# A mask carried as a 65th field, and four changes of order in a recommender tower

## The edit

It has five parts.

- The mask becomes a 65th column of each sample in `bd`, written once; G has 65 fields, the last being the sum of h1. The mask product and the two copies of its result go.
- The rows of the third group are selected after quad 10 in place of 11, its products begin at slot 14 in place of 15, and the split of W1's chunk 2 moves from slot 14 to 16.
- The first half of layer 2 is done in two blocks of 32 fields, one after quad 123 and one after the last quad, in place of 11 fields after each quad from 122 on.
- The first group's contractions 11 to 15 use W0's two halves one after the other (two products each); DVE adds the halves at slot 6, for the later groups.
- The seventh G product moves from slot 123 to 124.

```diff
+FG = F + 1
-LOW_AT = [1, 3, 14, 18, 20, 7, 9, 11]
+LOW_AT = [1, 3, 16, 18, 20, 7, 9, 11]
-BASE_AT = [None, 2, 11]
-W0_SUM_AT = 8
+BASE_AT = [None, 2, 10]
+W0_SUM_SLOT = 6
-HEAD = [None, 4, -1, 5, 0]
+HEAD = [None, 4, -2, 5, 0]
-G_SLOT = [15] * (TILES - 1) + [11]
+G_SLOT = [15] * (TILES - 1) + [12]
-L2_FROM = 122
-L2_STEP = 11
+L2_AT = 123
...
-        gbuf = sb("gbuf", [P, F, S])
+        gbuf = sb("gbuf", [P, FG, S])
-        bd_hi = sb("bd_hi", [P, 2, TS // 2, F], F32R)
+        bd_hi = sb("bd_hi", [P, 2, TS // 2, FG], F32R)
+        h1sum = gbuf[:, F, :]
... (GpSimd, once)
+            for out, op in ((bd_hi, ALU.mult), (bd_lo, ALU.subtract)):
+                both = half_mask[:].unsqueeze(1).to_broadcast([P, 2, TS // 2])
+                nc.gpsimd.tensor_tensor(out[:, :, :, F], both, both, op).then_inc(bd_ready, 1)
... (ACT)
-                    copy(h1sum[:, 0:S - TS], small[:, 0:S - TS], h1sum_part)
-            copy(h1sum[:, S - TS:], sum_last, h2sum_ready)
... (DVE)
-                if n == W0_SUM_AT:
-                    w0_add(2)
                 product(0, n)
...
+                if s == W0_SUM_SLOT:
+                    dve.wait_ge(z_used, NT0)
+                    w0_add(2)
... (PE, contract)
+                if g == 0 and n in range(*W0_PARTS[2]):
+                    nc.tensor.matmul(out, w0[:, n, :], moving, start=first, stop=False)
+                    nc.tensor.matmul(out, w0b_sb[:, n - 1, :], moving, start=False, stop=last).then_inc(z_used, 1)
+                    return
... (PE, g_product)
-                nc.tensor.matmul(sum_last if t == TILES - 1 else small[:, t * TS:(t + 1) * TS], h1[:, t % 2, :], mask_sb[:], start=True, stop=True).then_inc(g_ready, 1)
... (PE, slots)
-                for i in L2_FIELDS.get(s, ()):
-                    if i == 0:
-                        l2_free()
-                    layer2(0, i)
+                if s == L2_AT:
+                    l2_free()
+                    for i in range(L2_SECOND):
+                        layer2(0, i)
-            for i in L2_LATE:
+            for i in range(L2_SECOND, F):
                 layer2(0, i)
```

More of the change, by code:

```diff
@@ L178 @@
     CHUNKS_AT.setdefault(min(k for k in range(WHOLE_QUADS, 2 * QUADS) if k % QUADS * QUAD // CH == c), []).append(c)
-L2_FIELDS = {s: range(min(F, (s - L2_FROM) * L2_STEP), min(F, (s - L2_FROM + 1) * L2_STEP)) for s in range(L2_FROM, SLOTS)}
-L2_LATE = range(min(F, max(0, SLOTS - L2_FROM) * L2_STEP), F)
 W2_SLOT, W2_STEP, W2_LATE = 24, 5, 7
@@ L225, in tower @@
         ones = sb("ones", [1, S])
-        mask_sb = sb("mask_sb", [P, TS])
         half_mask = sb("half_mask", [P, TS // 2])
@@ L243, in tower @@
         xs_lo = sb("xs_lo", [P, TILES, F], F32R)
-        bd_hi = sb("bd_hi", [P, 2, TS // 2, F], F32R)
-        bd_lo = sb("bd_lo", [P, 2, TS // 2, F], F32R)
+        bd_hi = sb("bd_hi", [P, 2, TS // 2, FG], F32R)
+        bd_lo = sb("bd_lo", [P, 2, TS // 2, FG], F32R)
         acc_d = sb("acc_d", [P, 2, QUAD * N])
@@ L252, in tower @@
         h0sum = sb("h0sum", [P, S])
-        h1sum = sb("h1sum", [P, S])
         h0_whole = sb("h0_whole", [P, P])
@@ L314, in tower @@
         h2turned = sem("h2turned")
-        h1sum_part = sem("h1sum_part")
         h2sum_ready = sem("h2sum_ready")
@@ L342, in tower @@
         select_a, select_b = select[:, 0, :], select[:, 1, :]
-        g_halves = [gx[:, 0:TS // 2 * F], small[:, 512 - TS // 2 * F:]]
+        g_halves = [gx[:, 0:TS // 2 * FG], small[:, 512 - TS // 2 * FG:]]
         l2_out = [l0bank[:, 0:N], l0bank[:, N:2 * N]]
-        g_last = [yq[:, bank, 0:TS // 2 * F] for bank in G_LAST_BANK]
+        g_last = [yq[:, bank, 0:TS // 2 * FG] for bank in G_LAST_BANK]
+        h1sum = gbuf[:, F, :]
         lin1_out = [gx[:, 0:S]] + [yq[:, bank, 0:S] for bank in LIN1_BANK[1:]]
         h2_out, lin2_out, y_out_bank = l0bank[:, 2 * N:2 * N + S], small[:, 512 - P:], yq[0:1, G_LAST_BANK[1], 0:S]
-        sum_last = yq[:, G_LAST_BANK[0], 512 - TS:]
         dense_rows = [slice(m * BLOCK, m * BLOCK + D) for m in range(H1 // P)]
@@ L433, in _ @@
                 if c == 0:
-                    sp.dma_start(mask_sb[:], mask).then_inc(masks_in, 16)
-                    sp.dma_start(half_mask[:], mask2).then_inc(masks_in, 16)
+                    sp.dma_start(half_mask[0:F, :], mask[0:F, 0:TS // 2]).then_inc(masks_in, 16)
+                    sp.dma_start(half_mask[F:P, :], mask2[F:P, :]).then_inc(masks_in, 16)
             def bring_base(g):
@@ L485, in block_diagonal @@
                 if t >= 2:
-                    pool.wait_ge(g_ready, t - 1)
+                    pool.wait_ge(g_ready, 2 * (t - 1))
                 pool.wait_ge(xs_lo_ready, g + 1)
                 for out, in_ in ((bd_hi, xs_hi), (bd_lo, xs_lo)):
-                    nc.gpsimd.tensor_tensor(out[:, t % 2], in_[:, t:t + 1, :].bitcast(F32).to_broadcast([P, TS // 2, F]),
+                    nc.gpsimd.tensor_tensor(out[:, t % 2, :, 0:F], in_[:, t:t + 1, :].bitcast(F32).to_broadcast([P, TS // 2, F]),
                                             half_mask[:].unsqueeze(2).to_broadcast([P, TS // 2, F]), ALU.mult).then_inc(bd_ready, 1)
@@ L589, in g_out @@
             def g_out(t):
-                act.wait_ge(g_ready, t + 1)
+                act.wait_ge(g_ready, 2 * (t + 1))
                 for half in range(2):
                     s0 = t * TS + half * TS // 2
-                    copy(gbuf[:, :, s0:s0 + TS // 2].rearrange("p i s -> p s i"), g_halves[half].rearrange("p (s i) -> p s i", i=F),
+                    copy(gbuf[:, :, s0:s0 + TS // 2].rearrange("p i s -> p s i"), g_halves[half].rearrange("p (s i) -> p s i", i=FG),
                          g_taken)
@@ L600, in g_out_last @@
                 copy(gbuf[:, first:last, s0:s0 + TS // 2].rearrange("p i s -> p s i"),
-                     g_last[0].rearrange("p (s i) -> p s i", i=F)[:, :, first:last], g_taken)
+                     g_last[0].rearrange("p (s i) -> p s i", i=FG)[:, :, first:last], g_taken)
             def h1_high(t):
@@ L606, in h1_high @@
                 if t >= 2:
-                    act.wait_ge(g_ready, t - 1)
+                    act.wait_ge(g_ready, 2 * (t - 1))
                 copy(h1_hi[:, t % 2, :], h1[:, t % 2, :], h1_hi_ready)
@@ L661, in _ @@
                     g_out(TILES - 2)
-                    copy(h1sum[:, 0:S - TS], small[:, 0:S - TS], h1sum_part)
             act.wait_ge(l2_ready, 1)
             copy(h2part[:, 0, :], l2_out[0], h2part_ready)
-            act.wait_ge(g_ready, TILES)
+            act.wait_ge(g_ready, 2 * TILES)
             g_out_last(0, L2_SECOND)
-            g_out_last(L2_SECOND, F)
-            copy(h1sum[:, S - TS:], sum_last, h2sum_ready)
+            g_out_last(L2_SECOND, FG)
             act.wait_ge(l2_ready, 2)
@@ L793, in fold_step @@
                     if t >= 2:
-                        dve.wait_ge(g_ready, t - 1)
+                        dve.wait_ge(g_ready, 2 * (t - 1))
                     nc.vector.tensor_tensor(h1[:, t % 2, :], acc[:, 0:N], acc[:, N:2 * N], ALU.add).then_inc(fold, 1)
@@ L855, in _ @@
             h1_low(TILES - 1)
-            dve.wait_ge(g_ready, TILES)
+            dve.wait_ge(g_ready, 2 * TILES)
             s0 = S - TS // 2
-            for first, last in ((0, L2_SECOND), (L2_SECOND, F)):
+            for first, last in ((0, L2_SECOND), (L2_SECOND, FG)):
                 nc.vector.tensor_copy(gbuf[:, first:last, s0:S].rearrange("p i s -> p s i"),
-                                      g_last[1].rearrange("p (s i) -> p s i", i=F)[:, :, first:last]).then_inc(g_taken_last, 1)
+                                      g_last[1].rearrange("p (s i) -> p s i", i=FG)[:, :, first:last]).then_inc(g_taken_last, 1)
             dve.wait_ge(h2turned, 1)
@@ L917, in contract @@
                 wait_product(pe, g, n)
-                nc.tensor.matmul(out, w0[:, n, :], z[:, zi % ZBUFS, 0:WIDTH[g]], start=first, stop=last).then_inc(z_used, 1)
+                moving = z[:, zi % ZBUFS, 0:WIDTH[g]]
+                if g == 0 and n in range(*W0_PARTS[2]):
+                    nc.tensor.matmul(out, w0[:, n, :], moving, start=first, stop=False)
+                    nc.tensor.matmul(out, w0b_sb[:, n - 1, :], moving, start=False, stop=last).then_inc(z_used, 1)
+                    return
+                if g == 1 and n == W0_PARTS[2][0]:
+                    pe.wait_ge(w0_sum[2], 1)
+                nc.tensor.matmul(out, w0[:, n, :], moving, start=first, stop=last).then_inc(z_used, 1)
             def bank_free(k):
@@ L978, in lin1_h1 @@
             def lin1_h1(m):
-                nc.tensor.matmul(lin1_out[m], wt1_sb[:, 1, m * P:(m + 1) * P], h1sum[:], start=False, stop=False)
+                nc.tensor.matmul(lin1_out[m], wt1_sb[:, 1, m * P:(m + 1) * P], h1sum, start=False, stop=False)
             def g_product(t):
                 pe.wait_ge(h1_hi_ready, t + 1)
-                pe.wait_ge(bd_ready, 2 * (t + 1))
+                pe.wait_ge(bd_ready, 2 * (t + 2))
                 out = g_halves
```

(28 more changed lines are left out.)

## What the kernel has to compute

```python
e = stack([tbl_f[ids[:, f]] for f in range(64)], axis=1)          # 512 x 64 fields x 16
def cin(x0, xi, W):                                               # W: (64 * Fi, 128)
    return einsum('bid,bjd,ijn->bnd', x0, xi, W.reshape(64, Fi, 128))
h0 = cin(e, e, W0); h1 = cin(e, h0, W1); h2 = cin(e, h1, W2)
z = concatenate([h0, h1, h2], axis=1).sum(axis=-1)                # sum over d: 512 x 384
h = maximum(concatenate([z, dense_ctx], axis=1) @ W_top1 + b_top1, 0)
h = maximum(h @ W_top2 + b_top2, 0)
y = h @ W_top3                                                    # 512 x 1
```

## Where the time went without the edit

| | |
|---|---|
| median of 3 runs | 176.27 us (175.21 to 176.31) |
| profiled execution: its time | 176.06 us |
| profiled execution: span of the slowest core | 174.3 us (cores 171.3 to 174.3) |
| busy: PE | 162.0 us, 93% |
| busy: DVE | 137.5 us, 79% |
| busy: ACT | 103.3 us, 59% |
| busy: GpSimd | 96.3 us, 55% |
| busy in the window from 68 to 100 us | PE 32.00, DVE 30.51 us |
| wait of PE for h_lo in the seventh G, at 153.7 us | 0.64 us |
| chain that ended last | PE 72%, DVE 13%, issue 5%, DMA 4%, ACT 3% |

### Profiler output for the unedited kernel

How to read it: one execution, slowest core, us unless ns; L and a number is a source line. 1 busy time by engine, 2 the same in 40 slices (tenths; PEclk the granted TensorE clock), 3 DMA queues, 4 the chain that set the end, 5 groups by cost and what they waited for, 6 DMA issues and landing times.

```text
span 174.3 us, 3299 instructions; the slowest of 8 cores (171.3 to 174.3 us)
## 1 busy us (share of the span) xinstructions
PE 162.0 (93%) x967; PEld 121.9 (70%) x967; DVE 137.5 (79%) x442; ACT 103.3 (59%) x354; POOL 96.3 (55%) x105
## 2 busy tenths in 40 slices
PE   6938999989499899999999999999999999989994
PEld 3417843757388587787888788878878867756893
DVE  1037688793999969999988999999785999988502
ACT  2031179986823468983776698657587939950201
POOL 3781088889866347689933614353439771980000
PEclk9995799999999999999999999999999999999999
DMA  4888996266334869398588985896685458000000
GB/s 66 247 201 243 273 271 193 43 100 113 64 64 74 147 132 200 83 184 162 127 166 156 190 176 114 170 171 132 118 175 115 88 96 295 2 2 4 0 4 4
DMA packets 16086, 22.50 MB, mean 129 GB/s; under 512 B 3075, under 2 KB 9028, under 8 KB 16068
## 3 DMA queue, kind: packets, MB, share of 16 engines
q0 software_dynamic: 6208, 9.70, 33.9%
q1 hardware_dynamic: 9860, 12.58, 26.1%
HBM read 12.31 MB, written 0.00 MB: 71 GB/s over the span
## 4 chain that ended last, share of the span: by engine, by line
PE 72%; DVE 13%; issue 5%; DMA 4%; ACT 3%; POOL 2%; DVEq 0%; ACTq 0%
PE l0bank L918 16%; PE yq L959 14%; PE yq L960 13%; PE yq L961 13%; PE l0bank L966 4%; DVE acc_d L762 4%; PE yq L956 4%; DMA raw<-tables_dram,idx 3%; PE gx L997 2%; POOL raw L472 2%; DVE z L395 2%; DVE w_lo L687 1%; PE small L999 1%; DMA ids_sb<-ids_dram 1%; ACT acc_p L585 1%
## 5 line engine op out<-in xcount | busy, mean ns | idle before, releaser
L585 ACT ACTIVATE tmp<-yq,xs 128x128 f32<-128x128 f32 x224 | 63.2, 405 | 21.5 <-PE yq L961 18.1
L762 DVE SCALAR_TENSOR_TENSOR acc_d<-yq,xs,acc_d 128x128 f32<-128x128 f32 x188 | 52.2, 340 | 4.9 <-PE yq L961 3.8
L959 PE MATMUL yq<-w_hi,h_hi 128*128 128x512 f32 x117 | 55.9, 478 | 0.0
L499 POOL DMA_DIRECT2D acc_p<-tmp x36 | 32.8, 911 | 36.9 <-ACT tmp L585 29.9
L960 PE MATMUL yq<-w_lo,h_hi 128*128 128x512 f32 x117 | 46.0, 393 | 0.0
L961 PE MATMUL yq<-w_hi,h_lo 128*128 128x512 f32 x117 | 45.9, 392 | 0.0
L918 PE MATMUL l0bank<-z,w 128*128 128x256 f32 (+1 forms) x170 | 41.6, 360 | 4.6 <-DVE z L395 4.3
L472 POOL DMA_INDIRECT raw<-tables_dram,idx x32 | 36.7, 1146 | 15.7 <-PE l0bank L918 7.7
L918 PEld LDWEIGHTS l0bank<-z,w 128*128 128x128 f32 x170 | 29.6, 207 | 13.7 <-issue 5.6
L959 PEld LDWEIGHTS yq<-w_hi,h_hi 128*128 128x128 f32 x117 | 22.0, 188 | 5.4 <-issue 1.0
L961 PEld LDWEIGHTS yq<-w_hi,h_lo 128*128 128x128 f32 x117 | 22.0, 188 | 5.0
(11 more groups left out here) (119 smaller groups left out, 170.4 us busy)
## 6 DMA issues: line engine op xcount, KB each, us to landing
acc_p<-tmp POOLq DMA_DIRECT2D x36, 256.0 KB, 3.7
w_sb<-w_dram SPq DMA_DIRECT2D x8, 512.0 KB, 6.9
w_sb<-w_dram SPq DMA_DIRECT2D x16, 256.0 KB
gbuf<-w0b_dram SPq DMA_DIRECT2D x3, 320.0 KB, 8.3
w<-w0a_dram SPq DMA_DIRECT2D x2, 384.0 KB, 4.4
w<-wt_dram SPq DMA_DIRECT2D x3, 256.0 KB
raw<-tables_dram,idx POOLq DMA_INDIRECT x32, 3.9
z<-wt_dram SPq DMA_DIRECT2D x2, 256.0 KB
```

The lines of the kernel that those rows point to most:

```text
L499: nc.gpsimd.dma_start(acc_p[:, t % 2, chain, :], tmp[:, TMP_INDEX[k] % TMPS, :], accum_op=ALU.add).then_inc(pool_add[chain], 16)
L585: ins = nc.scalar.activation(out[:, m * N:(m + 1) * N], yq[:, k % YBANKS, m * N:(m + 1) * N], ACT.Copy, scale=xs[:, t, i:i + 1])
L762: ins = nc.vector.scalar_tensor_tensor(out=acc[:, cols], in0=yq[:, k % YBANKS, cols], scalar=xs[:, t, i:i + 1], in1=acc[:, cols], op0=ALU. ...
L959: nc.tensor.matmul(bank, h0_hi[:, g % 2, lhs], w1_hi[:, rhs], start=True, stop=False)
```

## Timing with the edit

The kernel now needs 2.0% more time.

| | before | after |
|---|---|---|
| median of 5 runs | 175.67 us (175.21 to 176.31) | 178.91 us (178.11 to 182.33) |
| ratio, 95% interval | | 1.0199 (1.0132 to 1.0267) |
| profiled execution: its time, span of the slowest core | 176.06, 174.3 us | 180.68, 178.9 us |
| spans of the eight cores | 171.3 to 174.3 us | 172.7 to 178.9 us |
| mean granted clock of the cores | 0.98 to 0.99 | 0.96 to 0.99 |

The change makes the kernel 2% slower.

What follows compares the result with a forecast made beforehand. The prediction took PE to bound the kernel after the first third. From 176.3 us it took 2.7 (mask), 1.4 (round trips) and 0.6 (seventh G), added 0.3 (last G) and 0.5 (first and third groups): 172.4 us, range 170.8 to 174.6.

Steps and rivals of the forecast that it cites:

- PE bounds the kernel to the end: After the first third: PE, busy for all of 68 to 100 us, sets the time; DVE close, 30.51 of 32.00 us.
- Four quads in a row may cost 0.3 us at the last G: End of the last tile: four quads in a row come faster than DVE takes them, adding 0.3 us.
- Four round trips between the kinds go: 1.4 us; the wait of 0.64 us goes: Layer 2's first half: fewer switches, some 0.35 us each, save 1.4 us; the seventh G no longer waits for h_lo.
- A mask product costs 0.42 us a tile: Each tile's G: no fp32 mask pair saves about 0.42 us, last tile 0.3; 3.2 us in all, 2.7 counted.
- Ten more passes in the first group cost 1.1 to 1.8 us: At the start: five more contractions in group 0, ten passes at a low clock, add an estimated 1.1 to 1.8 us.
- The prediction's net for the first and the third group: Start to 60 us: group 0's added passes against the shorter wait at group 2's products, net 0.5 us lost.
- About 1 us comes back at the third group: Group 2's products, made a quad sooner, shrink the 2.28 us wait; with DVE saturated to 60 us, about 1 us returns.
- The strongest way to slower: Whole kernel: DVE limits, PE's savings become waits, start's 1.1 us and 0.82 us sum stay; about 178.2 us, chance 0.03.

## Looking back

### Why the prediction was wrong

**The main cause.** The prediction, 172.4 us, held that PE bounds the kernel to the end, so that PE time saved there is time saved. That step failed. In the last tile DVE is level with PE: before, layer 2's small products filled PE just until DVE had the last h1, and PE waited 0.0 us. After the change PE waits 2.9 us ahead of the last G product, and with that wait the granted TensorE clock falls from 1.00 to 0.50 (2.4 to 1.2 GHz) on all eight cores, so that the stretch behind it takes 11.3 us in place of 8.9. The number that shows the cause: with 24 idle products in that wait the clock stayed at 1.00, that stretch took 8.7 us, and the time went from 1.020 to 1.002 of the kernel before, with the last G no earlier. The two blocks of layer 2 and the later seventh G alone, put into the kernel before, opened a wait of 1.8 us, and the clock fell and the kernel became 1.7% slower.

**The second cause.** The first group's part of the change, the doubled contractions and DVE's sum of W0 at slot 6, cost 2.3 to 2.5 us: 1.0 to 1.2 us at the start and 1.3 us at the end, where DVE's last h1 came later. With this part alone put back the ratio went from 1.020 to 1.006, with the wait at 2.1 us and the clock still falling. Against this, about 1 us was saved from the first to the sixth G, which the two blocks alone did not save.

The Trainium skill, "TensorE: Matmul & The Clock Gate", in Part 1, on the HAM clock gate, says that PE's clock is gated to half when PE has not been busy and comes back with activity; the traces agree (0.50 around the end of the wait, 1.00 again 4.6 to 7.0 us later under load).

**"Four quads in a row may cost 0.3 us at the last G."** This step failed, as a term of the sum far too small and as a mechanism left incomplete. That DVE would fall behind was named, but the wait was 1.8 us with the two blocks and the later seventh G alone, and 2.9 us in the whole change, of which 0.9 us came with the first group's part. What a wait does to the clock was in no term: the stretch behind the last G took 2.4 us more than before.

**"Four round trips between the kinds go: 1.4 us; the wait of 0.64 us goes."** As work of PE this was right: without its waits, PE's time between the sixth and the last G fell by 1.5 to 1.8 us with the two blocks (three pairs of kernels), and the old wait of 0.64 us fell to 0.2 us or nothing. As a gain it failed: with these two parts alone PE saved 2.5 us, and the last G came 0.6 us earlier.

**"A mask product costs 0.42 us a tile."** Right in kind and mis-sized. From a G product to the next quad took 0.79 us before (66.15 to 66.94) and 0.57 after (63.79 to 64.36): 0.22 us. The 0.10 us by which the next product is longer was counted to the mask, but it follows a G product without one too. From the first to the sixth G, five tiles, 1.0 us was saved (75.92 to 74.9 us on seven cores), where the prediction's size would give 2.1.

**"Ten more passes in the first group cost 1.1 to 1.8 us."** Right at the start: 6.24 to 7.46 us, and 6.42 us with the first group put back. That the same edit would cost as much again at the end, through DVE, was in no term. The prediction's net for the first and the third group was 0.5 us lost; 2.3 to 2.5 us were.

**"About 1 us comes back at the third group."** This failed: nothing came back. The wait for the products fell from 2.3 us to between 1.3 and 1.5 us, but from the first quad to the first G the cores took 44.67 us, and before the change 44.65 us on the five cores whose clock stayed at 1.00 there (45.06 on the other three). DVE was busy throughout from 47 to 57 us, before and after, as the prediction said; where PE's freed time went is open.

**The first group's part also moved the end.** Of the kernels with 65 fields, the three with doubled contractions took 21.6 to 21.7 us in the mean of the cores from the sixth G to the last, the two without them and without idle products 20.3 us. A sum of DVE that took 0.69 us without them took 1.62 us with them, behind one of GpSimd that had started 0.2 us earlier, and it also started 0.4 us late; together that is the difference. The Trainium skill, "SBUF — State Buffer", in the section on SBUF's two separate sides, says that DVE and GpSimd share a port pair that the first to start holds for its whole instruction, for DVE operations with two SBUF inputs against a GpSimd operation that reads SBUF; the trace agrees: whichever of the two sums starts second is the longer, DVE's 1.62 us in place of 0.69, GpSimd's 1.68 us in place of 1.28. Why DVE's sum starts late there is open, and so is which half of that part, the doubled contractions or the sum at slot 6, brings it.

**The strongest way to slower, as it was put:** that DVE limits the kernel and PE's savings turn into waits, while the start's 1.1 us and DVE's late sum of 0.82 us stay, at 178.2 us. Its mechanism is what happened at the end, but that its figure lies near the measured 178.9 us is luck: the sum had neither the clock (2.4 us) nor the later h1 (1.3 us), and it gave up the savings of the middle, of which about 1 us was made. It was given a chance of 0.03.

### What to carry to other kernels

Ahead of a change that makes the busiest engine quicker in one stretch, follow the partner's chain there: if both arrive together (no wait at the junction), the saving turns into a wait. Here 1.8 of 2.5 us did. A wait of PE costs more than its length if the clock falls behind it, and then the products behind it, not those ahead of it, get slower. Where the wait can't be removed, filler can be worth its place: work that is needed anyway, kept for that spot, as the six blocks of layer 2 were; or idle products no longer than the wait.

### What was not expected of the hardware

- With waits of 1.28 and 1.29 us ahead of the last G, the clock fell on three cores of eight and stayed at 1.00 on five; with 0.48 to 0.53 us it fell on three of eight too; with 1.8 us or more it fell on every undisturbed core. With no wait it fell on none. Ahead of the third group's products, at 42 to 48 us in the kernel before, a wait of 2.3 us brought the clock down on three cores of eight, where it made the stretch to the first G 0.4 us longer, and left it at 1.00 on five. So the length of the wait alone does not decide it, and one execution shows both outcomes at the same place. What decides is open.
- What a fall costs varies with how much of the work behind it runs at the lower clock: the 128 passes took 3.70 us at the full clock and 4.9 to 6.4 us with a part at the lower one.

The wait of 2.3 us in the kernel before, on core 2 and then on core 0, with their clocks (columns as in the windows above):

```profile
44.44 0.67 PE L918 MATMUL l0bank<-z,w 128*128 128x256 f32 x2 [2.27 <-DVE z L395]
46.00:48.00 2.00, 2.00 (x6) 1.52 (x6) 2.00 (x4) 0.00 (x0) 0.97 (x1) 0.50 0.31 42
...
46.01 0.67 PE L918 MATMUL l0bank<-z,w 128*128 128x256 f32 x2 [2.29 <-DVE z L395]
46.00:48.00 2.00, 1.99 (x9) 1.71 (x10) 2.00 (x9) 0.00 (x0) 1.42 (x2) 1.00 0.76 133
```
